# Narrow routed tiles computed with held rows, in a fused attention, expert and graph kernel

**Trace summary.** How to read it: one execution, slowest core, us unless ns; L and a number is a source line. 1 busy time by engine, 2 the same in 40 slices (tenths; PEclk the granted TensorE clock), 3 DMA queues, 4 the chain that set the end, 5 groups by cost and what they waited for, 6 DMA issues and landing times.

```text
span 1101.6 us, 27264 instructions
## 1 busy us (share of the span) xinstructions
PE 1070.5 (97%) x6943; PEld 949.4 (86%) x6943; DVE 877.0 (80%) x2589; ACT 556.7 (51%) x1573; POOL 619.3 (56%) x951
## 2 busy tenths in 40 slices
PE   7999998999999989999999999999999999999997
PEld 5667776888888879999999998888888888888886
DVE  4887778888888865887777866888888888888884
ACT  4766662433434357777777663434334333343332
POOL 3563333566666565777777653556556556555442
PEclk9999999999999989999999999999999999999999
DMA  6767764221221326777777731212212222222100
GB/s 178 244 207 218 237 193 132 65 71 63 79 74 57 108 80 204 239 218 250 232 232 241 234 107 45 62 62 79 72 62 79 69 67 74 69 67 74 55 22 22
DMA packets 134536, 136.04 MB, mean 123 GB/s; under 512 B 16492, under 2 KB 120392, under 8 KB 134472
## 3 DMA queue, kind: packets, MB, share of 16 engines
q1 hardware_dynamic: 125624, 126.06, 36.8%
q0 software_dynamic: 3072, 8.39, 2.2%
q10 hardware_dynamic: 5776, 0.83, 0.5%
HBM read 97.10 MB, written 38.14 MB: 123 GB/s over the span
## 4 chain that ended last, share of the span: by engine, by line
PE 76%; DVE 10%; POOL 5%; issue 5%; ACT 2%; DMA 1%; POOLq 0%; DVEq 0%; SPq 0%; ACTq 0%
PE bank L88 20%; PE bank L90 20%; PE bank L89 20%; PE bank L1814 8%; POOL rstd L361 2%; PE bank L1829 2%; DVE msplit L1559 2%; DVE stats L348 1%; PE bank L1759 1%; PE bank L1770 1%; DVE msplit L1566 1%; POOL veps L358 1%; DVE xn L368 1%; DVE mxn L368 1%; PE bank L1797 1%
## 5 line engine op out<-in xcount | busy, mean ns | idle before, releaser
L88 PE MATMUL bank<-wsplit,xT_lo 128*128 128x512 f32 x512 | 207.9, 406 | 0.9 <-ACT my L1025 0.9
L89 PE MATMUL bank<-wsplit,xT_hi 128*128 128x512 f32 x512 | 202.4, 395 | 0.0
L90 PE MATMUL bank<-wsplit,xT_hi 128*128 128x512 f32 x512 | 202.3, 395 | 0.0
L1456 DVE SCALAR_TENSOR_TENSOR even<-bank,gw,even 128x256 f32<-128x256 f32 x320 | 153.1, 478 | 26.6 <-PE bank L90 22.7
L657 POOL TENSOR_TENSOR aT_lo<-aT,aT_hi 128x256 fp32r<-128x256 f32 x126 | 93.9, 745 | 139.1 <-ACT aT L932 137.9
L740 POOL TENSOR_TENSOR h_lo<-hf,h_hi 128x512 fp32r<-128x512 f32 (+1 forms) x92 | 140.9, 1554 | 20.8 <-ACT hf L1019 20.3
L927 ACT CAST aT_hi<-bank 128x256 fp32r<-128x256 f32 x190 | 71.2, 375 | 128.8 <-PE bank L1814 126.7
L90 PEld LDWEIGHTS bank<-wsplit,xT_hi 128*128 128x128 f32 x512 | 96.1, 188 | 23.0
L88 PE MATMUL bank<-mT,msplit 128*128 128x256 f32 (+1 forms) x368 | 104.4, 284 | 5.4 <-issue 3.5
L88 PE MATMUL bank<-gnn_hi,aT_lo 128*128 128x256 f32 x384 | 108.0, 281 | 0.9 <-DVE aT_lo L1397 0.9
L943 ACT ACTIVATE hid<-bank 128x256 f32<-128x256 f32 x128 | 47.9, 375 | 119.5 <-PE bank L90 119.5
(11 more groups left out here) (218 smaller groups left out, 3195.6 us busy)
## 6 DMA issues: line engine op xcount, KB each, us to landing
wraw<-in_L_ffn_w_dram SPq DMA_DIRECT2D x92, 512.0 KB, 4.8
kept<-st SPq DMA_DIRECT2D x64, 192.0 KB, 2.1
xa<-in_x_dram SPq DMA_DIRECT2D x64, 128.0 KB, 2.2
vin<-kept SPq DMA_DIRECT2D x64, 128.0 KB, 2.1
xin<-in_x_dram SPq DMA_DIRECT2D x64, 128.0 KB, 2.2
out_dram<-xo SPq DMA_DIRECT2D x64, 128.0 KB
routed_x<-zeros SPq DMA_DIRECT2D x22, 256.0 KB, 2.4
adjin<-in_adj_dram SPq DMA_DIRECT2D x64, 64.0 KB, 2.1
```

Source lines behind the costliest of these rows:

```text
L88: pe.matmul(out, lhs_lo, rhs_hi, start=first, stop=False)
L89: pe.matmul(out, lhs_hi, rhs_lo, start=False, stop=False)
L90: return pe.matmul(out, lhs_hi, rhs_hi, start=False, stop=last)
L1456: nc.vector.scalar_tensor_tensor(out=dst[:, :], in0=bank[EXPERT_BANK[c]][:, h * D:(h + 1) * D], scalar=gw[g.par][:, e:e + 1], in1=start[:, ...
```

**Starting point.**

| what | value |
|---|---|
| time, median of 3 runs | 1102.23 us (1101.54 to 1106.23) |
| the profiled execution's own time; its span | 1103.35 us; 1101.6 us |
| PE, PEld busy over the span | 97%, 86% |
| DVE, ACT, POOL busy over the span | 80%, 51%, 56% |
| granted TensorE clock, mean | 0.997 of full speed |
| one period of three tiles, 503.70 to 536.36 us | 32.66 us |
| in it PE, DVE, ACT, POOL busy | 32.60, 26.02, 24.71, 24.21 us |
| in it DMA engines busy; moved | 0.74; 234 GB/s |

**Task.**

```python
def _L1_ffn_ref(x, expert_weights, expert_indices, w1, w2):
    ...
    flat_ids = expert_indices.reshape(-1)          # 2048 rows x 2 choices
    order = jnp.argsort(flat_ids)
    bin_ids = flat_ids[order]
    token_ids = order // TOP_K
    xg = x_flat[token_ids]
    y = jnp.zeros_like(xg)
    for e in range(NUM_EXPERTS):                   # 8; w1[e] 256x1024, w2[e] 1024x256
        h = jax.nn.gelu(xg @ w1[e], approximate=False)
        y = jnp.where((bin_ids == e)[:, None], h @ w2[e], y)
    w = expert_weights.reshape(-1)[order][:, None]
    out = jnp.zeros((T, hs), x.dtype).at[token_ids].add(w * y)
    return out.reshape(in_shape)
...
x = x + _L1_ffn_ref(_layernorm(x, axis=-1), ...)
```

**Change tried.** For a narrow tile layer 1 now holds the 128 rows in the array and streams 512 columns of the first weights, so the hidden values come out with the rows on the partitions. They go through one Gelu into `hf`, are transposed by TensorE into banks 4 and 5 after layer 2 of the tile ahead (`turn_hidden`), and are split from there: high part on ScalarE (`high_hidden`), low part on VectorE (`low_hidden`); GpSimd no longer splits narrow tiles. In the step of a narrow tile VectorE makes both low parts of the second weights behind each other, ahead of the next rows, ScalarE puts `keep_y` between the two high parts, and TensorE turns the next rows at three quarters of layer 2. Wide tiles keep their layer 1; counts of semaphores are adapted (`parts_before` and the like, left out).

```diff
 # GpSimd
             def tile_step(g):
-                split_h(g, range(3))
+                if is_wide(g.n):
+                    split_h(g, range(3))
                 if has_next(g, 2):
                     rstd_rows(g.n + 2)
-                split_h(g, [3])
+                if is_wide(g.n):
+                    split_h(g, [3])
...
 # ScalarE
+            def gelu_narrow(g):
+                j = g.n
+                wait_from(act, sem("layer2_done"), j - 1)
+                for c in range(2):
+                    act.wait_ge(sem("layer1_done"), parts_before(j) + c + 1)
+                    act.wait_ge(sem("h_split"), wide_parts_before(j) - KF // 2 + c + 1)
+                    nc.scalar.activation(hf[c][:, :], bank[2 + c][:, :], ACT.Gelu).then_inc(sem("gelu"), 1)
+
+            def high_hidden(g):
+                for c in range(2):
+                    act.wait_ge(sem("h_turned"), narrow_parts_before(g.n) + c + 1)
+                    nc.scalar.copy(h_hi[g.par][:, c * F // 2:(c + 1) * F // 2], bank[4 + c][:, :]).then_inc(
+                        sem("hT_hi"), 1)
...
             def tile_step(g):
-                if not (isinstance(g.n, int) and g.n == 1):
+                if is_wide(g.n):
+                    if g.n > 1:
+                        keep_y(g.plus(-2))
+                    split_w2(g.n - 1)
+                else:
+                    split_w2(g.n - 1, parts=[0])
                     keep_y(g.plus(-2))
-                split_w2(g.n - 1)
-                if has_next(g, 1):
+                    split_w2(g.n - 1, parts=[1])
+                if not is_wide(g.n):
+                    gelu_narrow(g)
+                    high_w1_first(g.n + 1)
+                    high_rows(g.n + 1)
+                    high_w1(g.n + 1, [1])
+                    high_hidden(g)
+                elif has_next(g, 1):
                     gelu(g, range(3))
                     high_w1_first(g.n + 1)
                     high_rows(g.n + 1)
...
 # VectorE
+            def low_hidden(g):
+                wait_from(dve, sem("layer2_done"), g.n - 1)
+                for c in range(2):
+                    dve.wait_ge(sem("hT_hi"), narrow_parts_before(g.n) + c + 1)
+                    f = slice(c * F // 2, (c + 1) * F // 2)
+                    nc.vector.tensor_tensor(h_lo[g.par][:, f], bank[4 + c][:, :], h_hi[g.par][:, f].bitcast(F32),
+                                            ALU.subtract).then_inc(sem("hT_split"), 1)
+
             def tile_step(g):
                 low_w2(g.n - 1, parts=[0])
+                if not is_wide(g.n):
+                    low_w2(g.n - 1, parts=[1])
                 if has_next(g, 1):
                     rows_apply(g.n + 1)
-                low_w2(g.n - 1, parts=[1])
+                if is_wide(g.n):
+                    low_w2(g.n - 1, parts=[1])
                 if has_next(g, 1):
                     prepare(g.n + 1)
                 if has_next(g, 2):
                     rows_stats(g.n + 2)
+                if not is_wide(g.n):
+                    low_hidden(g)
...
 # TensorE
+            def layer1_wide(j):
...
-                    wait_from(pe, sem("gelu"), (j - 1) * 4 + (q + 1))
+                    if j > 0 and (is_wide(j - 1) or q < 2):
+                        pe.wait_ge(sem("gelu"), parts_before(j - 1) + q + 1)
+                    elif j > 0:
+                        pe.wait_ge(sem("hT_split"), narrow_parts_before(j - 1) + q - 1)
...
+            def layer1_narrow(j):
+                for c in range(2):
+                    pe.wait_ge(sem("w1_split"), j * 2 + c + 1)
+                    pe.wait_ge(sem("gelu"), parts_before(j - 1) + c + 1)
+                    f = slice(c * F // 2, (c + 1) * F // 2)
+                    for k in range(KD):
+                        s = slice(k * P, (k + 1) * P)
+                        last = split_product(nc.tensor, bank[2 + c][:, :], (mT_hi[:, s], mT_lo[:, s]),
+                                             (m1h[:, k, f], m1l[:, k, f]), k == 0, k == KD - 1)
+                    last.then_inc(sem("layer1_done"), 1)
+
+            def turn_hidden(j):
+                for c in range(2):
+                    pe.wait_ge(sem("gelu"), parts_before(j) + c + 1)
+                    for i in range(KF // 2):
+                        last = nc.tensor.transpose(bank[4 + c][:, i * P:(i + 1) * P], hf[c][:, i * P:(i + 1) * P],
+                                                   ident[:, :])
+                    last.then_inc(sem("h_turned"), 1)
+
-            def layer2(g):
+            def layer2(g, between=None):
...
                     for m in range(KF):
+                        if between is not None and h == 1 and m == KF // 2:
+                            between()
...
             def tile_step(g):
                 layer1(g.n)
-                if has_next(g, 1):
-                    turn_tile(g.n + 1)
-                layer2(g.plus(-1))
+                if not is_wide(g.n):
+                    layer2(g.plus(-1), between=lambda: turn_tile(g.n + 1))
+                else:
+                    if has_next(g, 1):
+                        turn_tile(g.n + 1)
+                    layer2(g.plus(-1))
+                if not is_wide(g.n):
+                    turn_hidden(g.n)
```

More of the change, by code:

```diff
@@ L316, in halves, with is_wide, parts_before, wide_parts_before @@
             return HALVES if ORDER[j] < WIDE else 1
+        def is_wide(j):
+            return halves(j) == HALVES
+        def parts_before(j):
+            return sum(KF // 2 if is_wide(i) else 2 for i in range(j))
+        def wide_parts_before(j):
+            return sum(KF // 2 for i in range(j) if is_wide(i))
+        def narrow_parts_before(j):
+            return sum(2 for i in range(j) if not is_wide(i))
         def uses(j, h):
@@ L737, in split_h @@
                 for q in parts:
-                    pool.wait_ge(sem("gelu"), g.n * (KF // 2) + (q + 1))
+                    pool.wait_ge(sem("gelu"), parts_before(g.n) + q + 1)
                     s = slice(q * width, (q + 1) * width)
@@ L983, in high_rows @@
                 act.wait_ge(sem("m_turned"), j + 1)
-                wait_from(act, sem("layer1_done"), 4 * j)
+                wait_from(act, sem("layer1_done"), parts_before(j))
                 width = halves(j) * D
@@ L994, in high_w1_first, with split_w2 @@
             def high_w1_first(j):
-                act.wait_ge(sem("layer1_done"), 4 * j)
+                act.wait_ge(sem("layer1_done"), parts_before(j))
                 high_w1(j, [0])
-            def split_w2(j, last=False):
+            def split_w2(j, last=False, parts=range(2)):
                 if last:
-                    act.wait_ge(sem("layer1_done"), 4 * TILES)
+                    act.wait_ge(sem("layer1_done"), parts_before(TILES))
                 else:
                     wait_from(act, sem("layer2_done"), j)
-                for q in range(2):
+                for q in parts:
                     act.wait_ge(sem(f"w2_in{q}"), (j + 1) * 16)
@@ L1015, in gelu @@
                 for q in parts:
-                    act.wait_ge(sem("layer1_done"), j * 4 + (q + 1))
-                    wait_from(act, sem("h_split"), (j - 1) * 4 + (q + 1))
+                    act.wait_ge(sem("layer1_done"), parts_before(j) + q + 1)
+                    if j > 0:
+                        act.wait_ge(sem("h_split"), wide_parts_before(j) - KF // 2 + q + 1)
                     nc.scalar.activation(h_hi[g.par][:, q * width:(q + 1) * width], bank[2 + q][:, 0:width], ACT.Gelu)
                     nc.scalar.activation(hf[q][:, 0:width], bank[2 + q][:, 0:width], ACT.Gelu).then_inc(sem("gelu"), 1)
+            def gelu_narrow(g):
[10 more added lines that the diff above has]
+                        sem("hT_hi"), 1)
             def keep_y(g):
@@ L1883, in layer1 @@
                 pe.wait_ge(sem("m_split"), j + 1)
+                if is_wide(j):
+                    layer1_wide(j)
+                else:
+                    layer1_narrow(j)
+            def layer1_wide(j):
                 width = halves(j) * P
@@ L1903, in layer2 @@
                     for m in range(KF):
+                        if between is not None and h == 1 and m == KF // 2:
+                            between()
                         if h == 0 and m % (KF // 2) == 0:
                             pe.wait_ge(sem("w2_split"), j * 2 + m // (KF // 2) + 1)
-                        if h == 0 and m % 2 == 0:
-                            pe.wait_ge(sem("h_split"), j * 4 + (m // 2 + 1))
+                        if is_wide(j) and h == 0 and m % 2 == 0:
+                            pe.wait_ge(sem("h_split"), wide_parts_before(j) + m // 2 + 1)
+                        if not is_wide(j) and m % (KF // 2) == 0:
+                            pe.wait_ge(sem("hT_split"), narrow_parts_before(j) + m // (KF // 2) + 1)
                         at = m * halves(j) * P + h * P
@@ L1948, in _ @@
             steps_of_tiles(tile_step)
-            pe.wait_ge(sem("gelu"), TILES * (KF // 2))
```

(1 more changed line is left out.)

**Effect.** The edit hardly moved the run time (+0.43%).

The changed kernel takes 1109.05 us (median of 4 runs, 1105.81 to 1110.12) beside 1102.91 us for the kernel before: a ratio over all these runs of 1.0043 with a 95% interval of 1.0024 to 1.0062, slower by 0.2 to 0.6% (the two medians alone lie 6.1 us apart). The profiled execution took 1105.81 us, the quickest of the four, with a span of 1104.1 us against 1101.6 us; so the trace shows 2.5 us of a difference that the runs put at about 4.7 us (0.43% of 1102.9 us).

The account below looks back on a forecast made before the run. TensorE was taken to bound the routed tiles; 1.65 us saved per narrow tile, less waits of 0.3 and 0.5 us, left about 0.85 to 0.95 us, 6 to 6.5 us in all: 1095.8 us, range 1089.5 to 1102.5 us.

Parts of the forecast that it names:

- terms for TensorE: Narrow tile's layer 1 from 5.3 to 2.8 us, added transposes 0.85 us: 1.65 us saved a tile, 11.5 us for seven.
- 0.3 us of wait in layer 2 of the wide tile ahead: Layer 2 there comes 2.5 us earlier and waits 0.3 us for low parts of its second weights.
- the last term, "0.5 us": Behind layer 2 of the wide tile ahead: added VectorE passes, ScalarE copies and later second-weight loads cost another 0.5 us.
- The prediction's own worst case: VectorE's chain limits the period: 2.5 us wait in each narrow tile, 1108 us; slower by over 0.5% had chance 0.10.

**Why the prediction was wrong.**

The prediction forecast 1095.8 us, faster; the kernel got slower by 0.43%.

Its terms for TensorE were right. It put the narrow tile's layer 1 at 2.8 us instead of 5.3 us and the added transposes at 0.85 us; 2.75 and 0.80 us were measured, a saving of 1.76 us in six of the seven narrow tiles and 1.5 us in the first, some 12 us in all. Its 0.3 us of wait in layer 2 of the wide tile ahead, for low parts of the second weights, met the size in the period of three tiles looked at closely (0.31 us; 0.54 us on average over six), but by luck: there layer 2 went on at 491.08 us, just behind GpSimd's low part of the hidden values, which ended at 491.02 us, and only two of the seven tiles waited for the second weights, 1.5 us together.

The step that failed is the last term, "0.5 us" for second weights whose loads start later and for the passes added on ScalarE and VectorE. It was counted as a small delay of single passes. What came in its place was 1.7 us a narrow tile on average over six periods of the trace, as a wait two steps later: layer 1 of the second wide tile behind each narrow one, which had followed without a gap, waited for its split rows, 9.0 us in seven waits. In the one period, which is among the longer ones, 1.88 us more went around the narrow tile's layer 2 and 0.39 us more into the layer 1 ahead of it, and the sum is -1.76 + 0.31 + 0.39 + 1.88 + 0.15 = +0.97 us; the average over six periods is +0.52 us.

The main cause of the measured outcome: with TensorE's narrow step shortened by 1.76 us, the work of the other engines between it and layer 1 of the second wide tile, with 0.2 us of slack there before, came late by two separate paths, and the change itself lengthened both. One is the narrow tile's second weights. VectorE now normalizes the next rows behind both low parts; SyncE, in order, issues the weights behind a load that waits for those rows; they were issued 7.3 us after the start of narrow layer 1 (485.93 to 493.22 us) instead of 6.5 us, while the layer 2 of that step ended 9.3 us after it instead of 11.5 us. ScalarE then stood 1.7 us at a transfer for which it had not waited before. The other is the turn of the next rows at three quarters of layer 2: VectorE idled 15.1 us in all ahead of the rows' split, and everything behind it piled up. This path shows once the weights come early: VectorE's work on them then fell beside GpSimd's passes, where a low part took 2.31 us instead of 1.22 us (read from the trace; no run took GpSimd's passes away). That both hold the kernel back is shown by runs: issuing the weights first alone left the kernel slower (ratio 1.0069, layer 1 still waiting 7.9 us), turning the rows at half of layer 2 alone gave 1.0019 (8.1 us), and the two together gave 0.9970 with 3.2 us.

Two other explanations fell, and one is only narrowed. The hidden values' copies and passes are not needed for the loss: a kernel with the new orders and TensorE's time cut as much, but without them, was slower still (1.0093), though GpSimd did more work in it. Cut to a quarter, with the weights issued first, they left the wait at 8.0 us and gave back about 0.3% elsewhere; but VectorE then waited for GpSimd instead, so a share of theirs in the wait is not ruled out. The low parts directly behind each other are not it: undoing that alone made the kernel slower still, 1116.15 us, since layer 2 then waited for the second part, up to 1.5 us at a time and 8.6 us in all. Nor were the transfers out of bandwidth: from 490 to 493 us, when the weights could have been on their way, the DMA engines were busy for 0.16 of their time or less.

The prediction's own worst case, VectorE's chain as the limit at 2.5 us a tile and 1108 us, was close in time to what came, in part by luck, with the mechanism half right: VectorE's order had a part in it, in-order SyncE and ScalarE the other. The views to have looked at were the timelines of SyncE and of ScalarE in the step behind the change: in the kernel before, layer 1 of the second wide tile starts just as its rows are split (split ends at 506.6 us, layer 1 starts at 506.81 us), so that any delay on that path shows.

What stays open: even with both mended only 0.3% of the 1.1% that TensorE saves arrives. Waits for low parts (2.7 us) and for the rows' transfer, now behind the weights, remain; what each is worth was not tried. Nor was there a run with the change's orders and the narrow layer 1 left as it was, so the orders' own cost, without the shorter step, is not known.

**What to carry to other kernels.**

A saving on a packed engine is worth only what the nearest chain without slack lets through, and that chain may end a step later, on a buffer filled by engines that were not touched: look in the profile of before for work that starts within a few tenths of a microsecond of what releases it (0.2 us here). Moving work to a later place to spare one wait also moves every issue that an in-order queue has behind it; follow the queue, not only the operands. When one remedy leaves a wait as it was, try it together with the other before dropping it: two paths that arrive at about the same time hide each other.

**What the runs showed of the hardware.**

VectorE and GpSimd slowed each other. The low part of weights, 128x1024 with both inputs in SBUF, took 1.22 us alone and 2.31 us while GpSimd subtracted two tiles in SBUF; the normalization of two half tiles took 0.73 us and 1.71 us. GpSimd's low part of one piece of the hidden values (128x512) took 1.29 us with VectorE idle and some 2.28 us beside its passes. All these stand in the changed kernel's trace. So a small lateness grows: with the weights issued first and the turn at three quarters, VectorE began the second weights' low parts 13.3 us after the start of narrow layer 1 and ended them at 18.3 us, under GpSimd's passes; with the turn at half, in a good period, it began at 12.9 us and ended at 15.9 us. The Trainium skill, "SBUF — State Buffer", section "Who interferes with whom", says that a VectorE instruction with two SBUF inputs contends with a GpSimd instruction that reads SBUF; by that rule the trace agrees, with 1.22 against 2.31 us. The normalization has one large input and slowed too, which that sentence does not cover.

A matmul of these float32 operands cost TensorE 0.111 us at 128 columns, 0.12 us at 256 and 0.229 us at 512, each with a weight load of its own and at a granted clock of 1.00: from 256 to 128 columns almost nothing was saved. The Trainium skill, "TensorE: Matmul & The Clock Gate", section "Back-to-back issue gap", gives sustained spacings of about 81 ns at 128 and 131 ns at 512 columns; the measured ones here are longer, and they decide.
